# Stream opening inside the last batch of the second latent attention

**Trace summary.** The page is one execution under the profiler, slowest core; times in us unless marked ns, Lnnn a source line. Parts: engine busy times, 40 slices in busy tenths (PEclk is TensorE's granted clock), DMA queues, the critical chain, the costliest instruction groups (busy, mean ns, idle before and its releaser), DMA issues. The chain is left out here.

```text
span 3347.8 us, 89254 instructions
## 1 busy us (share of the span) xinstructions
PE 3202.3 (96%) x34218; PEld 2635.2 (79%) x34218; DVE 2408.9 (72%) x7923; ACT 1946.7 (58%) x4769; POOL 820.8 (25%) x828
## 2 busy tenths in 40 slices
PE   6999989999999999999999969999889999999999
PEld 5888878888888888888888848888667777777787
DVE  4777778777788777788777637777666777777764
ACT  3555556666666666666666626565455555555553
POOL 2333322222222222222222323333210111111100
PEclk9999999999999999999999989999999999999999
DMA  6000000000000000000000040000000000000000
GB/s 241 1 1 1 1 8 27 21 21 17 17 18 25 18 25 18 15 21 21 21 22 18 12 162 1 1 1 1 1 1 1 2 1 1 1 5 5 5 8 10
DMA packets 51338, 66.84 MB, mean 20 GB/s; under 512 B 4962, under 2 KB 40291, under 8 KB 49379
## 3 DMA queue, kind: packets, MB, share of 16 engines
q1 hardware_dynamic: 50914, 61.13, 5.7%
HBM read 58.56 MB, written 2.56 MB: 18 GB/s over the span
## 5 line engine op out<-in xcount | busy, mean ns | idle before, releaser
L1404 DVE SCALAR_TENSOR_TENSOR d_acc<-d_raw,d_taps,d_acc 128x255 f32<-128x255 f32 x1116 | 627.4, 603 | 127.7 <-ACT d_raw L1392 114.5
L2482 ACT ACTIVATE s_probs<-s_probs,s_nmax 128x128 f32<-128x128 f32 (+1 forms) x768 | 287.0, 446 | 176.9 <-DVE s_nmax L203 176.2
L1659 ACT COPY d_power<-bank 128x768 f32<-128x768 f32 x320 | 259.0, 810 | 216.3 <-PE bank L1652 216.3
L203 DVE CUSTOM_DVE_ANT_0 s_probs<-bank,mask 128x128 f32<-128x128 f32 (+1 forms) x768 | 225.5, 349 | 108.0 <-PE bank L2463 107.9
L746 POOL TENSOR_TENSOR a_q<-a_rope 64x512 f32<-64x512 f32 x128 | 164.8, 1288 | 533.7 <-DVE a_recip L814 314.0
L1390 ACT ACTIVATE d_acc<-bank,d_tap_bias,d_taps 128x256 f32<-128x256 f32 x372 | 189.9, 561 | 162.9 <-PE bank L1368 156.4
L783 ACT ACTIVATE a_area<-a_area,a_nmax 128x128 f32<-128x128 f32 (+1 forms) x512 | 226.4, 443 | 85.7 <-DVE a_nmax L203 84.9
L203 DVE CUSTOM_DVE_ANT_0 a_area<-bank,mask 128x128 f32<-128x128 f32 (+1 forms) x512 | 159.0, 355 | 133.3 <-PE bank L764 130.8
L809 ACT COPY a_area<-bank 128x512 f32<-128x512 f32 (+1 forms) x260 | 137.2, 580 | 117.4 <-PE bank L800 117.4
L736 DVE TENSOR_TENSOR a_rope<-bank,a_sinT 32x512 f32<-32x512 f32 x256 | 177.4, 693 | 5.6
L1804 POOL TENSOR_TENSOR d_o_rs<-d_o_var,minus_half 128x4 f32<-128x4 f32 x64 | 69.6, 1087 | 402.3 <-DVE d_o_var L1798 402.3
(11 more groups left out here) (287 smaller groups left out, 8621.7 us busy)
## 6 DMA issues: line engine op xcount, KB each, us to landing
d_alpha<-d_alpha_rows SPq DMA_DIRECT2D x64, 256.0 KB, 3.6
d_g_decay<-d_running_rows SPq DMA_DIRECT2D x32, 258.0 KB, 3.5
a_w_o<-in_a_w_o SPq DMA_DIRECT2D x2, 2048.0 KB, 16.8
a_area<-in_a_q_nope SPq DMA_DIRECT2D x2, 1536.0 KB, 8.2
x<-in_x SPq DMA_DIRECT2D x8, 256.0 KB, 16.8
d_wk<-in_d_wk SPq DMA_DIRECT2D x1, 2048.0 KB
d_wq<-in_d_wq SPq DMA_DIRECT2D x1, 2048.0 KB
d_wv<-in_d_wv SPq DMA_DIRECT2D x1, 2048.0 KB
```

The costliest lines, as they stand in the source:

```text
L203: return core.nc.vector.tensor_tensor_reduce(out=out, in0=scores, in1=core.mask[:, blocks], scale=-1.0, scalar=HIGHEST, op0=ALU.add, op1=A ...
L1404: last = nc.vector.scalar_tensor_tensor(out=convolved(G, r)[:, j, d:T], in0=raw[:, r % 2, j, 0:T - d], scalar=taps[:, r // 2, h, 3 - d:4 - ...
L1659: nc.scalar.copy(power[:], b_step[:, :, 0:3 * P]).then_inc(g.step_out, 1)
L2482: last = nc.scalar.activation(own, own, ACT.Exp, scale=-1.0, bias=nmax[:, s % 2, t, i:i + 1])
```

**Starting point.**

| what | us |
|---|---|
| median of 3 runs | 3354.06 (3353.66 to 3354.33) |
| the profiled execution's own time | 3349.63 |
| span of the profile | 3347.8 |
| PE busy | 3202.3 (96%) |
| DVE busy | 2408.9 (72%) |
| ACT busy | 1946.7 (58%) |
| POOL busy | 820.8 (25%) |
| mean granted PE clock | 0.99 |

**Reference program.**

```python
x = x + L0_attn_a(layernorm(x)); x = x + L0_ffn(layernorm(x))      # ternary ffn
x = x + L0_attn_b(layernorm(x)); x = x + L0_ffn(layernorm(x))      # gated delta, ternary ffn
x = x + L1_attn_a(layernorm(x))     # second latent attention, 16 heads, causal softmax
x = x + L1_ffn(layernorm(x))        # closing stream: ffn items
x = x + L1_attn_b(layernorm(x))     # closing stream: rotary items
x = x + L1_ffn(layernorm(x))

def L1_ffn(hidden):                 # H = 16 heads of 16, mod scale 0.1
    attn = causal_attention(rmsnorm(hidden, ln1_w), Wq, Wk, Wv, Wo)
    mod = 0.1 * tanh(attn @ A)
    h = rmsnorm(hidden, ln2_w)
    gate = silu(h @ W_in.T + mod * (h @ A) @ B)
    return hidden + gate * (h @ W_up.T) @ W_down.T
```

**Patch.** The mla call moves into `small_stream`, which hands it a `StreamOpening` of four functions. In slots 0 to 5 of the last batch these do what the set-up block and slots -5 to -1 did for item 0, and the layer normalisation and residual addition of item 1. The stream's loop starts at slot 0, and the set-up block is gone; filling `s_v` with ones moves to the start of the attention, behind the query weights on POOL. Item 0's transposes, its first queries and keys, and its values go to PSUM bank 0 in place of bank 7. `s_qk` and `s_qm` lie over buffers of the attention. In the diff, the index of the layer normalisation (`j - 1` becomes `item_ln(j)`, `j` becomes `item_ln(j + 1)`), the passing of arguments and the other places of `bank_of` are left out.

```diff
@@ -889,6 +894,9 @@
                         sp.dma_start(core.x[:, b], ins["x"][b]).then_inc(core.others_in, 16)
                 for w_ in following:
                     w_.issue(sp)
+                if not after_attention:
+                    for w_ in following:
+                        w_.wait(sp)
                 if after_attention:
                     sp.wait_ge(tern.weight_step, WEIGHT_STEPS)
                     sp.dma_start(tern.w_rows, w_ste[:]).then_inc(tern.w_stored, 16)
@@ -939,6 +948,8 @@
                             ternary_transposes_pe(pe, ternary_in(it))
                         if p == 7:
                             ternary_y_pe(pe, ternary_in(it))
+                    if stream_slot >= 0:
+                        opening.pe(pe, stream_slot)
                     if last_slot == 1:
                         pe.wait_ge(*g.latT_ready(NB - 2, 2))
                         pe.wait_ge(tern.added, NB - 2)
@@ -1014,6 +1026,8 @@
                             ternary_stats_dve(dve, ternary_in(it))
                         if p == 7:
                             ternary_add_dve(dve, ternary_in(it))
+                    if stream_slot >= 0:
+                        opening.dve(dve, stream_slot)
                     if last_slot == 0:
                         dve.wait_ge(tern.added, 1)
                         ln_stats_dve(core, dve, DELTA_AT, 0)
@@ -1064,6 +1079,8 @@
                             prep_late_act(act, it)
                     if ternary_in(it) is not None and p == 6:
                         ternary_copy_act(act, ternary_in(it))
+                    if stream_slot >= 0:
+                        opening.act(act, stream_slot)
                     if last_slot == 1:
                         act.wait_ge(*g.lat_in_psum(NB - 2, NT))
                         act.wait_ge(tern.y_in_psum, NB - 2)
@@ -1104,6 +1121,8 @@
                     ternary_bias_pool(pool, 1)
                 query_weights_pool(pool)
                 pool.wait_ge(*g.rms_ready(-1, 1))
+                if not after_attention:
+                    opening.set_up_pool(pool)
                 rope_pool(pool, 0)
                 rope_pool(pool, 1)
                 for n in range(PAIRS_ALL):
@@ -1128,6 +1147,8 @@
                             ternary_bias_pool(pool, ternary_in(it))
                     spread_pool(pool, n)
                     pool.wait_ge(*g.recip_spread(0, n + 1))
+                    if n >= (NB - 1) * PAIRS and not after_attention:
+                        opening.pool(pool, n - (NB - 1) * PAIRS)
                 if after_attention:
                     opening.silu(pool, 0, 2)
                     opening.silu(pool, 0, 3)
@@ small_stream, buffers @@
         xT = sb("xT", [P, TOKENS_DEEP, KC, T])
-        tanh_mod, modh = sb("tanh_mod", [P, T]), sb("modh", [P, MOD_DEEP, T])
-        gate_t, silu = sb("gate_t", [P, 2, T]), sb("silu", [P, 2, T])
-        hidden = sb("hidden", [P, STEPS_DEEP, T])
-        biased, cosines, sines = (sb(n, [P, 2, T]) for n in ("biased", "cosines", "sines"))
-        qk = sb("qk", [P, 2, ROUNDS, 2, T])
-        qm = sb("qm", [P, 2, ROUNDS, 2, T])
-        nmax = sb("nmax", [P, 2, NT, GS])
-        probs = sb("probs", [P, 2, GS, SCORE_COLS])
-        probsT = sb("probsT", [P, GS, SCORE_COLS])
-        turned, scaled = sb("turned", [P, T]), sb("scaled", [P, T])
-        recip = sb("recip", [P, T // VW, 1])
-        oT = sb("oT", [P, OT_DEEP, KC, T])
+        lay = Overlay(nc)
+        qk = lay("s_qk", [P, 2, ROUNDS, 2, T])
+        qm = lay("s_qm", [P, 2, ROUNDS, 2, T])
 
         heads, b_side, b_step, b_y = (core.banks[:, 0:GS], core.bank[7],
                                       (core.bank[4], core.bank[5]), core.bank[6])
@@ small_stream, set-up @@
-        def prepare_dve(dve):
-            wf.wait(dve)
+        def scale_dve(weights, scales):
+
+            for w in weights:
+                for c in range(KC):
+                    last = nc.vector.tensor_scalar(flat(w[:, c]) if len(w.shape) == 4 else w[:, c],
+                                                   flat(w[:, c]) if len(w.shape) == 4 else w[:, c],
+                                                   scales[:, c:c + 1], None, ALU.mult)
+            last.then_inc(g.scaled_weights, 1)
+
+        def modulation_weights_dve(dve):
             for c in range(KC):
-                for w in (wf.q, wf.k):
-                    nc.vector.tensor_scalar(flat(w[:, c]), flat(w[:, c]), wf.ln1[:, c:c + 1], None,
-                                            ALU.mult)
-                nc.vector.tensor_scalar(wf.v[:, c], wf.v[:, c], wf.ln1[:, c:c + 1], None, ALU.mult)
-                for w in (wf.w_in, wf.w_up):
-                    nc.vector.tensor_scalar(w[:, c], w[:, c], wf.ln2[:, c:c + 1], None, ALU.mult)
                 nc.vector.tensor_scalar(wf.a2[:, c], wf.a[:, c], wf.ln2[:, c:c + 1], None, ALU.mult)
             dve.wait_ge(g.prepared, 1)
-            nc.vector.tensor_copy(flat(wf.oa[:]), core.bank[0][:, 0:KC * P])
-
-        with nc.Block() as block:
-            @block.sync
-            def _(sp):
-                wf.wait(sp)
-                wr.wait(sp)
-
-            @block.tensor
-            def _(pe):
-                prepare_pe(pe)
-
-            @block.vector
-            def _(dve):
-                prepare_dve(dve)
-
-            @block.gpsimd
-            def _(pool):
-                nc.gpsimd.memset(v[:], 1.0)
-
+            nc.vector.tensor_copy(flat(wf.oa[:]), core.bank[0][:, 0:KC * P])\
+                .then_inc(g.scaled_weights, 1)
+
+        def item_ln(j):
+            return j - 1 + 2 * NB
+
+        def bank_of(j, r_=0):
+
+            return core.bank[0] if j == 0 and r_ == 0 else b_side
 
         def stats_dve(dve, j):
             kind, b = ORDER[j]
             producers = [i for i in range(j) if ORDER[i][1] == b]
             if producers:
                 need(dve, g.residual_done, producers[-1] + 1)
-            ln_stats_dve(core, dve, j - 1, b)
+            ln_stats_dve(core, dve, item_ln(j), b)
 
         def normalize_dve(dve, j):
             before = sum(kind == FFN for kind, _ in ORDER[:j])
             need(dve, g.r_ready, NT * before)
             need(dve, g.sumsq_ready, NT * before)
...
-                pe.wait_ge(*core.ln_out(j - 1, NT))
-            transpose_tokens_pe(core, b_side, r if is_ffn(j) else core.xn, None, j)\
+                pe.wait_ge(*core.ln_out(item_ln(j), NT))
+            transpose_tokens_pe(core, bank_of(j), r if is_ffn(j) else core.xn, None, j)\
                 .then_inc(core.xnT_in_psum.sem, 1)
 
         def xnT_act(act, j):
-            act.wait_ge(*core.xnT_in_psum(j - 1, 1))
+            act.wait_ge(*core.xnT_in_psum(item_ln(j), 1))
             old = j - TOKENS_DEEP
             if is_ffn(old):
...
@@ -2670,12 +2674,93 @@
 
             return s >= 0 and (not steps_at(s) or (s % SETS == 0 and is_ffn(s // SETS - 1)))
 
-        FIRST = -SETS - 1
+        def opening_pe(pe, slot):
+            if slot == 1:
+                pe.wait_ge(*mla.latT_ready(NB - 2, 2))
+                pe.wait_ge(tern.added, 2 * NB)
+                prepare_pe(pe)
+            elif slot == 3:
+                pe.wait_ge(g.scaled_weights, 1)
+                xnT_pe(pe, 0)
+            elif slot == 4:
+                pe.wait_ge(g.scaled_weights, 2)
+                pe.wait_ge(*core.xnT_ready(item_ln(0), 1))
+                qk_pe(pe, 0, 0)
+            elif slot == 5:
+                pe.wait_ge(g.qk_ready, 1)
+                v_pe(pe, 0)
+
+        def opening_dve(dve, slot):
+            if slot == 0:
+                wf.wait(dve)
+                dve.wait_ge(*core.x_updated(0, 1))
+                ln_stats_dve(core, dve, item_ln(0), 0)
+            elif slot == 1:
+                normalize_dve(dve, 0)
+                modulation_weights_dve(dve)
+            elif slot == 2:
+                var2_dve(dve, 0)
+                scale_dve((wf.q, wf.k, wf.v), wf.ln1)
+                r_dve(dve, 0)
+            elif slot == 3:
+                scale_dve((wf.w_in,), wf.ln2)
+            elif slot == 4:
+                scale_dve((wf.w_up,), wf.ln2)
+                stats_dve(dve, 1)
+            elif slot == 5:
+                normalize_dve(dve, 1)
+
+        def opening_act(act, slot):
+            if slot == 2:
+                squares_act(act, 0)
+            elif slot == 3:
+                xnT_act(act, 0)
+            elif slot == 4:
+                wf.wait(act)
+                qk_act(act, 0, 0)
+            elif slot == 5:
+                v_evacuate(act, 0)
+
+        def opening_pool(pool, slot):
+            if slot == 0:
+                ln_rstd_pool(core, pool, item_ln(0))
+                pool.wait_ge(*core.ln_rstd(item_ln(0), 1))
+            elif slot == 1:
+                residual_pool(pool, 0)
+                pool.wait_ge(g.residual_added, 1)
+            elif slot == 2:
+                rms2_pool(pool, 0)
+                pool.wait_ge(g.rms2_ready, 1)
+            elif slot == 4:
```

(72 more changed lines are left out.)

**Predicted.** PE was taken to bound the last batch (busy 43.67 of 46 us), with a serial 23.1 us behind it. Removing that, less 4.8 us of matmuls and 2.0 us of waits and slower first slot, gave 16.3 us: 3337.8 us, range 3333.0 to 3345.0.

**After the run.** New time over old: 0.9958, so close to no change.

The changed kernel takes 3339.49 us (median of 5 runs, 3336.22 to 3344.09) against 3353.66 us (5 runs, 3352.43 to 3354.33) of the kernel before: 14.2 us less, ratio 0.9958 with a 95% interval of 0.9944 to 0.9973. The profiled execution took 3336.22 us, its span is 3334.4 us, 13.4 us less than before. So the traces are compared with each other, and the medians with each other.

A forecast was written before the change was run, and what follows sets the result against it.

The forecast's parts named there:

- Step 1: Between the attention's last batch and the stream's first scores: a serial stretch that nothing overlaps leaves the path, 23.1 us.
- Step 2: Last batch of the attention: PE has next to no room, so its added matmuls cost their full time, 4.8 us.
- Step 3: Last batch: DVE, ACT and POOL have room (DVE idles 16.3 of 46 us, receives about 11); in-order queue waits 1.5 us.
- Step 4: First slot of the stream: an allowance of 0.5 us for it running slower.
- The way to the other side: Five new slots each hold DVE or PE about 5 us, giving about 3361 us; slower by over 0.2% had chance 0.02.

**Why the prediction was right, and which of its terms were off.**

(A slot is one pair of heads in the attention's loop, about 5.8 us; the last batch has slots 0 to 7 and two to drain. The closing stream runs 24 sublayers, called items, and item 0 is the first of them. The passage is the stretch between the attention's last residual and the stream's first scores.) The prediction was 3337.8 us, with a range from 3333 to 3345 us; 3339.5 us were measured, 14.2 us less than the kernel before where 16.3 us less were expected (counted from its earlier median, 3354.1 us). The main cause of the outcome is that the passage, in which each step waited for the one before on another engine, fell from 24.1 to 1.0 us, while the same work took only 7.15 us more inside the last batch.

- **Step 1, the serial passage leaves the path: 23.1 us.** Right to 0.1 us. That it is length on the path that counts, and not busy time, is shown by the kernel that moves only the set-up (the weight scaling, the products for the output weights, the filling of the values' buffer): the passage fell by 8.9 us, the last batch grew by 3.0 us, and the kernel took 3348.6 us against 3354.7 us (ratio 0.9973 to 0.9992). Of those 8.9 us, 6.9 are DVE's set-up work. The step took the first 8 us of the passage for work of DVE alone, but POOL filled the values' buffer beside it, and 1.6 of the 6.9 us went with that: the first scaling took 1.91 us beside the filling of 1.81 us, and 0.34 us for the same matrix's second half with POOL idle. The other 2.0 us are clock: item 0's values took 1.99 us in place of 3.78 us and its keys 1.70 us in place of 1.91 us. So the low clock (0.5 through most of the passage) was itself part of the 23.1 us.
- **Step 2, PE's share costs its full length in the last batch, 4.8 us.** Right. The slots that received eight matmuls of 256 columns grew by 1.81 and 1.71 us, and with the value matmuls made twice the slot grew by another 1.73 us. It holds only while PE sets the pace: 3.5 us of matmuls set into slot 7, where PE waits 1.16 us for DVE, cost 2.2 us.
- **Step 3, DVE, ACT and POOL have room, and the waits are 1.5 us.** The term was mis-sized: 2.4 us. The room was read from DVE's idle sum of 16.3 us in the batch, against 11 us of added work (it became 14.1 us: DVE was busy 44.8 us in place of 30.7 us from 2362 us to the last residual). But what counts is whether DVE is back for the next slot's maximum in time. In slot 2 the 3.0 us of scaling and the second normalisation kept it till 2386.6 us, and the next value products on PE came 1.67 us late. Of the 3.0 us, 1.3 us were lost beside POOL: the two scalings next to its addition of 1.27 us took 1.90 us, the two pairs behind them 0.61 and 0.60 us. No run kept POOL's addition away from them. In the kernel that moves only the set-up, where no round trip over POOL lies in the batch, the slot still came 1.14 us late. With the scaling moved into the batch before, that slot got only 0.3 us shorter, because DVE then waited 2.48 us for POOL's root; with the second normalisation moved a slot later as well, the step fell from 7.45 to 5.77 us, its length before. So scaling and round trip lay side by side, and each alone caused most of the wait: 1.14 us by the scaling, 1.37 us by the round trip. In slot 1 a further 0.6 us came from the first normalisation and the copy of the output weights, which were on DVE beside POOL's work; no run took these away alone.
- **Step 4, a slower first slot of the stream, 0.5 us.** Mis-sized: 0.8 us. The slot lost 0.9 us against the kernel before, of which 0.1 us came back behind it. The loss is the clock, by the run that gave PE matmuls in its waits from slot 6 on: the clock stayed at 1.00 and the slot took 6.52 us in place of 7.51 us. In the traces of four other kernels that prepare item 0 in the last batch without these matmuls, or with them in slot 7 alone, the clock fell as well, and the slot took 7.06 to 8.20 us.
- **A loss for which the prediction had no term, 1.65 us at item 10.** It is the biggest miss. It is a low clock too (0.51 and 0.63 from 2908 to 2912 us, behind a wait of 1.7 us of PE), but the trace of the kernel before has the same wait and no fall there. The six variants measured besides each have one or two such falls late in the stream, at about 2910 or about 3110 us, and the one trace of the kernel before has none. Whether it belongs to the change or to the execution that was traced is open.
- **The sum.** 23.1 less 7.15 (and 0.1 that had already been lost ahead of the last batch) less 0.8 less 1.65 is 13.4 us, the difference of the two spans. The median of the runs moved by 14.2 us; how its 0.8 us more are made up is not shown.
- **The way to the other side, five slots each held for 5 us,** did not come: the most held slot lost 1.67 us.

For the share of slot 1: the Trainium skill, SBUF — State Buffer, section "Who interferes with whom", says that a DVE instruction in a 2-port mode, which `tensor_scalar` can enter, and a GpSimd (POOL) instruction shut each other out for a whole instruction. The trace agrees: item 0's two `tensor_scalar` of 256 columns took 0.73 us where POOL stood still before, and 1.67 us beside POOL's 1.38 us in slot 1. The timeline of the changed kernel, DVE's normalisation and POOL's addition beside it:
```profile
2375.96 1.67 DVE L189 TENSOR_SCALAR xn<-x,mean_var,rstd 128x256 f32<-128x256 f32 x2
2376.09 1.38 POOL L751 TENSOR_TENSOR a_q<-a_rope 64x512 f32<-64x512 f32 x1 [3.25 <-DVE a_recip L819]
```

**What to carry to other kernels.**

A passage in which engines hand one item's steps to each other is worth its length, and moving it into a full stretch costs what the engine that sets the pace there is given, and the waits that the other engines' new work causes (here 4.8 and 2.4 us); count the pace-setting engine's instructions at the clock of the stretch they move to. Do not read the room of the other engines from a sum of idle time: ask for each slot when the engine must be back for the next link of the chain, and put a round trip over a second engine across a slot boundary, not inside a slot. Where DVE and POOL share a slot, do not take DVE's scalings at the length that they have alone. PE work is cheapest where PE already waits, and there it also kept the clock up.

**What the runs showed of the hardware.**

- The granted clock fell to 0.50 (1.2 in place of 2.4 GHz) in the stream's first slot, from 2427 to about 2431 us, without any long idle stretch ahead of it: from slot 6 of the last batch on, PE had waits of 0.9 to 1.3 us each with work between them. With four recorded matmuls in each wait it did not fall, and the slot took 6.52 us in place of 7.51 us. With eight calls' matmuls in slot 7 alone it fell, and the slot took 8.16 us.
- At the same wait of 1.7 us, near item 10 of the stream, the clock fell in one trace and not in the other, 1.65 us apart.
- Work taken away in front of item 0 gave back more than itself: with 6.9 us of DVE work less the passage was 8.9 us shorter, as eight matmuls then ran in 1.99 us rather than 3.78 us. These are one trace each; that the shorter idle stretch of PE (6.7 in place of 11.4 us) brought the clock back earlier is likely, not shown.
- DVE's w_in scaling, two instructions of 1024 columns, took 2 times 0.74 us with POOL idle and 2.41 us beside POOL's addition, which itself went from 1.27 to 1.73 us. A scaling of 256 columns took 0.34 us alone and 1.91 us beside POOL's filling of 2048 columns, which took 1.81 us.
